# Causal attention in a two-layer block: the triangle of the mask carried by the shift product, unit 1's probabilities in the ring, and a new order of the slots

**Profile.** The page is one execution under the profiler, slowest core; times in us unless marked ns, Lnnn a source line. Parts: engine busy times, 40 slices in busy tenths (PEclk is TensorE's granted clock), DMA queues, the critical chain, the costliest instruction groups (busy, mean ns, idle before and its releaser), DMA issues. The chain is left out here.

```text
span 1329.1 us, 25517 instructions; the slowest of 8 cores (1317.9 to 1329.1 us)
## 1 busy us (share of the span) xinstructions
PE 1220.7 (92%) x9809; PEld 519.1 (39%) x9809; DVE 943.8 (71%) x2216; ACT 723.9 (54%) x963; POOL 801.2 (60%) x576
## 2 busy tenths in 40 slices
PE   1399999999999999999999999999998898888897
PEld 1244444444444444444444444444434434111243
DVE  2857777767777767777767777777825887778245
ACT  1355655456555555554455545465556773267676
POOL 1446567775577666566665566665575761995066
PEclk9999999999999999999999999999998999579999
DMA  7000000000000000000000000000000001220000
GB/s 233 25 2 17 9 9 9 10 17 10 9 10 9 10 9 1 2 1 2 1 2 1 2 1 2 1 1 1 1 1 1 1 1 72 66 62 17 1 1 9
DMA packets 11372, 21.20 MB, mean 16 GB/s; under 512 B 1116, under 2 KB 5468, under 8 KB 10996
## 3 DMA queue, kind: packets, MB, share of 16 engines
q1 hardware_dynamic: 7092, 17.47, 4.2%
q10 hardware_dynamic: 4160, 2.10, 0.6%
HBM read 19.30 MB, written 0.26 MB: 15 GB/s over the span
## 5 line engine op out<-in xcount | busy, mean ns | idle before, releaser
L1127 POOL TENSOR_TENSOR total<-total,probs 128x1024 f32<-128x1024 f32 (+2 forms) x320 | 547.7, 1712 | 335.5 <-PE o L867 315.8
L989 ACT ACTIVATE probs<-pair_banks 128x1024 f32<-128x1024 f32 (+2 forms) x320 | 240.1, 769 | 301.4 <-PE pair_banks L857 161.2
L1194 DVE CUSTOM_DVE_ANT_0 masked<-pair_banks,consts_sb 128x384 bf16<-128x384 f32 (+3 forms) x512 | 222.8, 487 | 31.9 <-PE pair_banks L896 28.4
L867 PE MATMUL o<-probs,values 128*64 128x512 f32 (+3 forms) x1280 | 242.4, 482 | 0.5 <-ACT probs L989 0.5
L1197 DVE TENSOR_REDUCE maxima<-pair_banks 128x2 f32<-128x1024 f32 x128 | 156.8, 1226 | 20.7 <-PE pair_banks L896 14.5
L1630 POOL TENSOR_TENSOR hidden_low<-active,hidden_high 128x512 f16<-128x512 f32 x100 | 116.5, 1171 | 56.0 <-ACT hidden_high L1597 51.0
L896 PE MATMUL pair_banks<-k_high,q_high 64*128 64x512 f16 (+3 forms) x768 | 127.8, 330 | 7.8 <-DVE maxima L1194 3.0
L841 PE MATMUL pair_banks<-q_high,k_high 64*128 64x512 f16 (+3 forms) x768 | 126.9, 327 | 4.2 <-ACT probs L989 3.5
L857 PE MATMUL pair_banks<-shift,shift_rows 64*128 64x512 f16 (+3 forms) x768 | 125.1, 323 | 0.0
L843 PE MATMUL pair_banks<-q_high,k_low 64*128 64x512 f16 (+3 forms) x768 | 125.1, 323 | 0.0
L845 PE MATMUL pair_banks<-q_low,k_high 64*128 64x512 f16 (+3 forms) x768 | 125.1, 323 | 0.0
(11 more groups left out here) (341 smaller groups left out, 2455.4 us busy)
## 6 DMA issues: line engine op xcount, KB each, us to landing
w_raw<-in_w SPq DMA_DIRECT2D x16, 256.0 KB, 2.7
mlp_raw<-in_up SPq DMA_DIRECT2D x9, 256.0 KB, 2.7
mlp_raw<-in_down SPq DMA_DIRECT2D x9, 256.0 KB, 2.7
xT<-in_xT SPq DMA_DIRECT2D x1, 2048.0 KB, 19.6
tokens<-in_L_attn_x ACTq DMA_DIRECT2D x3, 512.0 KB, 27.2
w_qkv_raw<-in_w_qkv SPq DMA_DIRECT2D x3, 512.0 KB, 15.1
rope_sb<-in_rope SPq DMA_DIRECT2D x1, 1536.0 KB, 8.5
wmod<-in_wmod SPq DMA_DIRECT2D x1, 768.0 KB, 10.8
```

The lines of the kernel that those rows point to most:

```text
L867: pe.matmul(o_psum[DH0 * s:DH0 * (s + 1), c, q0 - c * CHUNK:q0 - c * CHUNK + n], v[i % 2][:, j, s, :], probs_of(i, u)[:, s, :], start=(j = ...
L989: nc.scalar.activation(probs_of(i, u), src[:, :, 0:unit(u)[3]], ACT.Exp, scale=SCALE).then_inc(probs_ready, 1)
L1127: nc.gpsimd.tensor_tensor(acc, acc, probs_of(i, u), ALU.add).then_inc(added, 1)
L1194: nc.vector.tensor_tensor_reduce(masked[turn.bank][:, s, 0:n], src[:, s, 0:n], const(chip, "mask_strip")[:, CHUNK - n:], 1.0, LOWEST, ALU. ...
```

**Old kernel.**

- time before, median of 3 runs: 1335.87 us (1335.4 to 1337.02)
- profiled execution, span of the slowest core: 1329.1 us (cores 1317.9 to 1329.1)
- TensorE matmul busy: 1220.7 us (92%)
- TensorE weight load busy: 519.1 us (39%)
- VectorE busy: 943.8 us (71%)
- ScalarE busy: 723.9 us (54%)
- GpSimd busy: 801.2 us (60%)
- granted TensorE clock, mean of core 7: 0.973

**Computes.**

```python
qkv = jnp.einsum('bsd,dthe->bsthe', x, w_qkv) + b_qkv          # d = 128, 16 heads of 64
q, k, v = (qkv[:, :, 0], qkv[:, :, 1], qkv[:, :, 2])
scores = jnp.einsum('bqhe,bkhe->bhqk', q, k) / jnp.sqrt(jnp.float32(head_dim))
causal = (jnp.arange(seq)[:, None] >= jnp.arange(seq)[None, :]).astype(scores.dtype)
scores = scores - 1000000000.0 * (1.0 - causal)
weights = jax.nn.softmax(scores, axis=-1)
answers = jnp.einsum('bhqk,bkhe->bqhe', weights, v)
out = jnp.einsum('bqhe,hed->bqd', answers, w_out) + b_out
```

**Patch.**

- The causal mask of a diagonal unit was added by a narrow pass and a wide pass. The wide pass is gone; the product with `shift` now runs over the 128 diagonal columns with the stationary matrix `far_keys` and over the other columns with `shift_rows`. For this, `minus_max`, from which the shift is made, holds `far_rows` in the columns where it held zeros, and the narrow pass uses `near_keys` and `near_mask`.
- `shift`, `shift_rows` and `minus_max` are bf16 where they were f16, and the shift job multiplies by `identb`.
- Unit 1's probabilities go into the ring, which has six tiles instead of four; only unit 0's are written into `total`. The add of unit 2 reads both ring tiles of units 1 and 2 and writes `total`, without a wait for the values products; adds on the first half of `total` wait for unit 0's values product.
- `ORDER` is new: `k` ahead of `q`, `out` ahead of `shift`, the maxima and values products in other places among the scores.
- `w_small`, `w1_raw` and `gate_sel_raw` lie in `own_centred` and `own_square` instead of tiles of their own (left out below, with the declarations of the new tiles, all [P, P] bf16 but `near_mask`, [P, 64]).

```diff
@@ -66,7 +66,7 @@
 _at = 0
-for _name, _n in (("ident", P), ("mask_strip", CHUNK), ("mask_kq", P), ("mask_crossed", P), ("ident_crossed", P), ("place_ctx", 32), ("place_sum", 32), ("prefer", EXPERTS),
+for _name, _n in (("ident", P), ("mask_strip", CHUNK), ("far_rows", P), ("far_keys", P), ("near_keys", P), ("near_mask", DH0), ("place_ctx", 32), ("place_sum", 32), ("prefer", EXPERTS),
                   ("key_pad", 1), ("head_rows", 4), ("rot_sign", 1)):
@@ -118,10 +118,11 @@
     put("mask_strip", np.where(np.arange(CHUNK)[None, :] - (CHUNK - P) > r[:, None], far, 0.0))
-    mask_kq = np.where(r[:, None] > r[None, :], far, 0.0)
-    put("mask_kq", mask_kq)
-    put("mask_crossed", np.roll(mask_kq, DH0, axis=0))
-    put("ident_crossed", np.roll(np.eye(P), DH0, axis=0))
+    row = r % DH0
+    put("far_rows", np.where((row[None, :] > 0) & (row[None, :] + DH0 > r[:, None]), far, 0.0))
+    put("far_keys", np.where(row[:, None] > 0, row[:, None] + DH0 == r[None, :], SH))
+    put("near_keys", row[:, None] + 1 == r[None, :])
+    put("near_mask", np.where(row[:, None] + 1 > r[None, :DH0], far, 0.0))
     ctx, tot, pad = np.zeros((P, 32)), np.zeros((P, 32)), np.zeros((P, 1))
@@ -338,14 +339,14 @@
                 link(nc.gpsimd.memset(chip.shift_rows[DH0 * s:DH0 * s + 1, :], SH))
-            nc.gpsimd.memset(chip.minus_max[:], 0.0)
 
             pool.wait_ge(loaded_const, 16)
+            nc.gpsimd.tensor_copy(chip.minus_max[:], const(chip, "far_rows").unsqueeze(1).broadcast_to([P, SEQ // P, P]))
             nc.gpsimd.tensor_copy(chip.ident16[:], const(chip, "ident"))
             nc.gpsimd.tensor_copy(chip.identb[:], const(chip, "ident"))
-            nc.gpsimd.tensor_copy(chip.mask_kq[:], const(chip, "mask_kq"))
-            nc.gpsimd.tensor_copy(chip.mask_crossed[:], const(chip, "mask_crossed"))
-            nc.gpsimd.tensor_copy(chip.ident_crossed[:], const(chip, "ident_crossed"))
+            nc.gpsimd.tensor_copy(chip.far_keys[:], const(chip, "far_keys"))
+            nc.gpsimd.tensor_copy(chip.near_keys[:], const(chip, "near_keys"))
+            nc.gpsimd.tensor_copy(chip.near_mask[:], const(chip, "near_mask"))
             for b in POOL_BATCHES:
@@ -598,21 +599,23 @@
 ORDER = [
-    ("q",), ("k",), ("earlier", 10), ("earlier", 11), ("sum",), ("score", 0), ("score", 1), ("score", 2), ("score", 3), ("score", 4),
-    ("max", 2, 0), ("values", 0), ("values", 1), ("max", 5, 1), ("score", 5), ("max", 4, 0), ("values", 2), ("max", 7, 1),
-    ("score", 6), ("max", 3, 0), ("values", 3), ("score", 7), ("max", 6, 0), ("values", 4), ("max", 7, 0), ("score", 8),
-    ("max", 6, 1), ("values", 5), ("score", 9), ("max", 5, 0), ("values", 6), ("values", 7), ("max", 0, 0), ("score", 10),
-    ("max", 1, 0), ("values", 8), ("values", 9), ("max", 4, 1), ("score", 11), ("v",), ("shift",), ("out",),
+    ("k",), ("q",), ("earlier", 10), ("earlier", 11), ("sum",), ("score", 0), ("score", 1), ("score", 2), ("score", 3), ("score", 4), ("max", 0,
+    0), ("values", 0), ("values", 1), ("max", 7, 1), ("score", 5), ("max", 3, 0), ("values", 2), ("score", 6), ("max", 1, 0), ("values", 3),
+    ("max", 2, 0), ("score", 7), ("max", 6, 1), ("values", 4), ("score", 8), ("max", 4, 0), ("values", 5), ("score", 9), ("max", 6, 0),
+    ("values", 6), ("score", 10), ("max", 5, 0), ("score", 11), ("max", 4, 1), ("values", 7), ("values", 8), ("values", 9), ("max", 5, 1),
+    ("max", 7, 0), ("v",), ("out",), ("shift",),
 ]
 ADDS = NU - 2
-PROBS_RING = 4
+RINGED = NU - 1
+PROBS_RING = 6
 
 assert [x[1] for x in ORDER if x[0] in ("earlier", "values")] == [*range(ORDER.count(("earlier", NU - 2)) * (NU - 2), NU), *range(NU - 2)]
+assert unit(0)[1] == 0 and unit(1)[1:4] == unit(2)[1:4] == (1, CHUNK, CHUNK)
 assert sorted(x[1:] for x in ORDER if x[0] == "max") == sorted((k, c) for k in range(SEQ // P) for c in range(k // 4 + 1))
@@ -724,7 +727,7 @@
         q_high, q_low, k_high, k_low = (two(name, [P, SEQ], F16) for name in ("q_high", "q_low", "k_high", "k_low"))
-        shift = two("shift", [P, SEQ], F16)
+        shift = two("shift", [P, SEQ], BF16)
         v = two("values0_", [P, SEQ // P, 2, DH0], F32)
@@ -744,6 +744,9 @@
         own_centred, own_square = (sb(name, [P, 2, CHUNK], F32) for name in ("own_centred", "own_square"))
+        w_small = own_centred[:].rearrange("p c n -> p (c n)")[:, 0:3 * CH]
+        w1_raw = own_centred[:].rearrange("p c n -> p (c n)")[:, 3 * CH:8 * CH].rearrange("p (k c) -> p k c", c=CH)
+        gate_sel_raw = own_square[0:3 * EXPERTS].rearrange("p c n -> p (c n)")
         own_deviation, own_compact = (sb(name, [P, 2 * CHUNK // 32], F32) for name in ("own_deviation", "own_compact"))
@@ -799,13 +802,13 @@
             _, c, _, n, _ = unit(u)
-            if u < 2:
+            if u == 0:
                 return total[i % 2][:, :, c * CHUNK:(c + 1) * CHUNK]
-            return probs[(ADDS * i + u - 2) % PROBS_RING][:, :, 0:n]
+            return probs[(RINGED * i + u - 1) % PROBS_RING][:, :, 0:n]
 
         def probs_before(i, u):
-            n = ADDS * i + u - 2 - PROBS_RING
-            return n // ADDS, n % ADDS + 2
+            n = RINGED * i + u - 1 - PROBS_RING
+            return n // RINGED, n % RINGED + 1
 
@@ -845,16 +848,18 @@
                     for s, rows in enumerate(ROWS0):
-                        first = (chip.identb, chip.mask_kq) if s == 0 else (chip.ident_crossed, chip.mask_crossed)
-                        pe.matmul(out[:, s, 0:DH0], first[0][rows, :], first[1][rows, 0:DH0], start=False, stop=False)
-                    for s, rows in enumerate(ROWS0):
-                        second = (chip.ident_crossed, chip.mask_crossed) if s == 0 else (chip.identb, chip.mask_kq)
-                        pe.matmul(out[:, s, 0:P], second[0][rows, :], second[1][rows, :], start=False, stop=False)
+                        pe.matmul(out[:, s, 0:DH0], chip.near_keys[rows, :], chip.near_mask[rows, :], start=False, stop=False)
                 if u == 0:
                     pe.wait_ge(shift_ready, i + 1)
-                for s, rows in enumerate(ROWS0):
-                    pe.matmul(out[:, s, 0:n], chip.shift_rows[rows, :], shift[par][rows, here], start=False, stop=True).then_inc(score_ready, 1)
+                own = P if diagonal else 0
+                for s, rows in enumerate(ROWS0 if diagonal else []):
+                    ins = pe.matmul(out[:, s, 0:own], chip.far_keys[rows, :], shift[par][rows, q0:q0 + own], start=False, stop=own == n)
+                    if own == n:
+                        ins.then_inc(score_ready, 1)
+                for s, rows in enumerate(ROWS0 if own < n else []):
+                    pe.matmul(out[:, s, own:n], chip.shift_rows[rows, :], shift[par][rows, q0 + own:q0 + n], start=False, stop=True)\
+                        .then_inc(score_ready, 1)
 
@@ -900,7 +905,7 @@
                     for k in range(SEQ // P):
-                        ins = pe.matmul(out[:, k // 4, (k % 4) * P:(k % 4 + 1) * P], minus_max[:, k, :], chip.ident16[:], start=True, stop=True)
+                        ins = pe.matmul(out[:, k // 4, (k % 4) * P:(k % 4 + 1) * P], minus_max[:, k, :], chip.identb[:], start=True, stop=True)
                 elif x[0] == "h":
@@ -979,11 +984,11 @@
                         before, w = probs_before(i, u)
-                        if u >= 2 and before >= 0:
+                        if u >= 1 and before >= 0:
 
 
-                            act.wait_ge(added, ADDS * before + w - 1)
+                            act.wait_ge(added, ADDS * before + max(w - 1, 1))
 
@@ -1115,16 +1120,17 @@
                 for u in range(2, NU):
-                    _, _, q0, n, _ = unit(u)
-                    if u == 2:
-
-                        pool.wait_ge(pv_done, 2 * (NU * i + 2))
+                    _, c, q0, n, _ = unit(u)
+                    if c == 0 and UNITS[0][1] == 0:
+
+                        pool.wait_ge(pv_done, 2 * (NU * i + 1))
 
                     acc = total[i % 2][:, :, q0:q0 + n]
-                    nc.gpsimd.tensor_tensor(acc, acc, probs_of(i, u), ALU.add).then_inc(added, 1)
+                    so_far = probs_of(i, 1) if u == 2 else acc
+                    nc.gpsimd.tensor_tensor(acc, so_far, probs_of(i, u), ALU.add).then_inc(added, 1)
                     if u == W_UNIT_POOL and i < W_PARTS:
```

More of the change, by code:

```diff
@@ L736, in attention0 @@
         centred4 = sb("centred4", [P, CHUNK // P, CH], F32)
-        w_small = sb("w_small", [P, 3 * CH], F32)
-        w1_raw = sb("w1_attn", [P, 5, CH], F32)
-        gate_sel_raw = sb("gate_sel_raw", [3 * EXPERTS, EXPERTS * P], F32)
         W_PARTS = 2 * EXPERTS * HT * P // CHUNK
@@ L1058, in _ @@
         def _(sp):
-            sp.dma_start(w_small[:], chip.w1_attn_dram).then_inc(loaded_small, 16)
-            sp.dma_start(gate_sel_raw[:], chip.gate_sel_dram).then_inc(loaded_sel, 16)
+            sp.dma_start(w_small, chip.w1_attn_dram).then_inc(loaded_small, 16)
+            sp.dma_start(gate_sel_raw, chip.gate_sel_dram).then_inc(loaded_sel, 16)
```

(15 more changed lines are left out.)

**After the run.** Run time went up by 0.67%.

| | before | after |
|---|---|---|
| time, median | 1335.87 us | 1347.32 us |
| ratio after / before, 95% interval | | 1.0067 (1.0041 to 1.0092) |
| span of the slowest core, profiled | 1329.1 us | 1347.9 us |
| first to last copy of `o_raw` (31 slots), core 6 | 877.6 us | 888.7 us |

The account below looks back on a forecast made before the run. The prediction took TensorE as the bound, busy 99.79 of 100 us from 500 to 600 us. From 1335.9 us it took 13.6 for the mask pass and 2.8 for waits and order, giving 1319.5 us, range 1311 to 1327.

Parts of the forecast that it names:

- both should mostly go. Little reaches TensorE.: GpSimd's 289.7 us wait for values products and ScalarE's 133.3 us for GpSimd mostly vanish; TensorE had waited only 2.4 us.
- strongest opposite case: New order makes a score or maximum meet an unfree bank: 0.6 us in 32 pairs, 19 us, about 1339 us; slower 0.04.
- 13.6 us off TensorE, all on the path: Dropping the wide mask pass of 256 diagonal units, 0.053 us each, shortens TensorE's work, and so the kernel, by 13.6 us.
- priced at 2 to 3 us: Unit 1 in the six-tile ring and the new order: 2 to 3 us gained in all, against under 1 us in setup.

**Why the prediction was wrong.**

**What made the kernel slower.** GpSimd's first add of a slot (onto `total`, the sum of the probabilities) now starts ahead of VectorE's multiply `normed` (the attention output times the inverse of its sums) and keeps it out until the add is over. The multiply took 2.57 us instead of 1.22; VectorE read the next maximum's bank late; and TensorE, whose banks go round in threes, stood 0.77 us in each of 30 slots (0.88 us from the start of the last score product to that of the next maximum, against 0.11 without the hold-up), 23 us in all. With that add made as two instructions, and everything else of the change in place, the attention's 31 slots (from the first to the last copy of an attention output) took 865.4 us instead of 888.7, and the kernel was 0.9% faster than before instead of 0.7% slower. With GpSimd's old wait for the values products put back instead, they took 870.5 us. So the change is a gain of 12.2 us in attention (877.6 to 865.4) with one collision of 23.3 us in it: 11.1 us slower, as measured.

The Trainium skill, "SBUF — State Buffer", section "Who interferes with whom", has this: a VectorE instruction with two inputs in SBUF and a GpSimd instruction that reads SBUF exclude each other, and the one that comes second is blocked until the first is over. The trace agrees: the multiply, with `o_raw` and `inverse` in SBUF, ended 1.08 us after GpSimd's add in all 30 slots in which it was issued into it, GpSimd's next add grew from 2.37 to 3.24 us, and halving the add brought the multiply to 1.48 us. In the one slot in which the multiply came first it took 1.22 us, and GpSimd's add 3.24. VectorE's transposes (1.25 us) and its reads of the maxima from PSUM kept their lengths.

**The step that failed: "both should mostly go. Little reaches TensorE."** With these words the prediction judged two waits: GpSimd's for the first two values products, 289.7 us or 9.7 us a slot, and ScalarE's for GpSimd to free a tile, 133.3 us. It took the first as waste, and its removal as harmless to TensorE. The wait cost little (without the collision, starting early was worth 5 us: 865.4 against 870.5), and it had a use that no semaphore names: it held GpSimd back until 0.5 us after the end of the multiply (505.41 to 505.90 us). The timeline before shows the multiply inside that idle time, and so that an earlier start would meet it; the removal reached TensorE with 23 us. GpSimd's idle time itself hardly went: it waited 270.4 us ahead of its first add in the kernel after, now for the exponential. ScalarE's wait for GpSimd did go, from 133.3 to 10.8 us, as said.

**The slower side was named by its form, not by its cause.** The prediction's strongest opposite case was a score or a maximum meeting a bank not yet free, at 0.6 us a slot: that is what happened, at 0.77 us. It was put on the order of the jobs, and a slower kernel was given 4 in 100. The order isn't the culprit: with GpSimd's early start kept and the old order put back, the slots took 897.1 us, 8 us more than with the new one. The maximum that is read late has 384 columns there instead of 128, and TensorE waited 34.5 us for it instead of 18.5. With GpSimd's old wait in place the new order does cost: 870.5 us against 863.3, where the waits that grew are those for the shift (7.4 us) and for a bank that a `tokens` job holds (6.1). A smaller collision of the same kind has a part in the first: `minus_max`, which VectorE makes for the shift, took 1.11 us instead of 0.20 in 16 slots, in which it was issued into a GpSimd instruction. And with the kernel before and only the order new, on the ring of four tiles, the order cost 40 us (918.0 against 877.6).

**"13.6 us off TensorE, all on the path": half right.** The prediction took the wide mask pass at 0.053 us for each of 256 diagonal units. The pass had that price: without it a diagonal unit took 0.053 to 0.056 us less, 13.8 us in all. But the new mask put alone into the kernel before shortened the slots by 2.5 us only (3.4 on another core), so "all on the path" failed. TensorE seemed busy 99.79 us in 100, and that busy time includes the modelled tails of the matmuls. In the kernel before, ScalarE waited 133.3 us for GpSimd to empty one of four tiles, and once the mask pass was gone TensorE waited for ScalarE, 9.4 us instead of 3.4. With six tiles and unit 1 in the ring beside the new mask, and GpSimd's wait and the old order kept, the slots took 863.3 us, 14.3 less than before, and the two waits fell to 4.5 us and to nothing. So the ring, which together with the order was priced at 2 to 3 us, is what lets the mask's gain through. What the ring gives without the mask is not known. In the kernel after, the gain is there too and is outweighed.

**What to carry to other kernels.**

When a change lets an engine start earlier, look in the trace at what every other engine does in the interval it moves into, not only at who was waiting; for VectorE and GpSimd look first for VectorE instructions with both inputs in SBUF, and if they must overlap, put the short critical one first or cut the long one into pieces. A busy share near 100% doesn't make TensorE the only limit: a wait one engine away (ScalarE for GpSimd, here) says that work taken off TensorE may come back as a gap. And a buffer ring and a job order are to be tried together: the same order cost 40 us with four tiles (and the old mask) and 7 us with six (and the new one).

**What the runs showed of the hardware.**

- A VectorE multiply of 128x1024 f32 with both inputs in SBUF takes 1.22 us beside an idle GpSimd and 2.57 us when issued 0.88 us into a GpSimd add of 2.37 us. Waiting counts as busy time in the profile: VectorE's busy time rose by 60 us with the same 2216 instructions, 41 us of it in this multiply.
- Two short VectorE instructions were held up too. `maxima<-maxima` (128x8, both inputs in SBUF) took 0.17 us by itself and 1.25 us when issued 0.03 us into a GpSimd add, and ended 0.02 to 0.03 us after it. `minus_max<-maxima` (128x16, one tensor input, in SBUF) took 0.20 us by itself and 0.68 to 1.17 us when issued 0.1 to 0.2 us into a GpSimd instruction, and ended 0.06 us after it.
- The exclusion holds for one instruction: the waiting multiply got in between two GpSimd adds, also where these stood back to back without a wait between them (first half 1.28 us, second half, held up, 2.26 us, the multiply 1.48 us); the GpSimd add behind it was held up by 0.87 us, and by 0.98 us when halved. In the one slot in which the multiply was issued first, 0.20 us ahead, it took 1.22 us and the add 3.24.
- A matmul pair of 64 rows and 128 columns in bf16 costs 0.053 us when it stands in a row of others, and splitting one moving operand of up to 512 columns into 128 and the rest cost nothing that the starts show: a diagonal unit of 512 columns without the pass of 128, and with the split, took 0.248 us from its first mask pass on instead of 0.301.
